# A recommender's embedding gather, transformer blocks and item product: three gather buffers, three output buffers, item loads in eight lots, stores of 64 rows

## What was changed

`emb` becomes three buffers of a pair each, used in turn by all pairs, so a gather waits for the add three pairs before. The output has three buffers in place of four. The 25 item loads go out in eight lots of 4 or 3, each after one more gathered pair (first step's second pair to fifth step's first). Each store is two transfers of 64 rows, and a drain waits for both.

```diff
-        emb = sb("emb", [P, U, W])
+        EMB = 3
+        emb = [sb(f"emb{i}", [P, 2, W]) for i in range(EMB)]
...
-        s_gath = pair("s_gath")
+        s_gath = [sem(f"s_gath{i}") for i in range(EMB)]
...
-        OUTS = 4
+        OUTS = 3
...
-            for g, many in enumerate(GROUPS):
-                sp.wait_ge(s_seq[1], g + 1)
+            for k, many in enumerate((4, 3, 3, 3, 3, 3, 3, 3)):
+                sp.wait_ge(s_seq[(k + 1) % 2], (k + 1) // 2 + 1)
                 for c in range(first, first + many):
-                    sp.dma_start(items[:, c, :], items_t[c]).then_inc(l_load[g], 16)
+                    sp.dma_start(items[:, c, :], items_t[c]).then_inc(l_load[c // GROUPS[0]], 16)
                 first += many
...
-                sp.dma_start(out[P * b:P * b + P, c * NC:c * NC + NC],
-                             ost[:, q % OUTS, :, :].rearrange("p h n -> p (h n)")).then_inc(l_st[q % OUTS], 16)
+                for h in range(2):
+                    r = P * b + D * h
+                    sp.dma_start(out[r:r + D, c * NC:c * NC + NC],
+                                 ost[D * h:D * h + D, q % OUTS, :, :].rearrange("p h n -> p (h n)")
+                                 ).then_inc(l_st[q % OUTS], 16)
...
-                if i > 0:
-                    pool.wait_ge(s_raw[p], i)
-                for u in (2 * p, 2 * p + 1):
+                g = PR * i + p
+                if g >= EMB:
+                    pool.wait_ge(s_raw[(g - EMB) % PR], (g - EMB) // PR + 1)
+                for e in range(2):
...
-                            out=emb[:, u, D * t:D * t + D], out_offset=None, in_=item_emb,
+                            out=emb[g % EMB][:, e, D * t:D * t + D], out_offset=None, in_=item_emb,
...
-                dve.wait_ge(s_gath[p], (i + 1) * (2 * T * 16))
+                dve.wait_ge(s_gath[(PR * i + p) % EMB], ((PR * i + p) // EMB + 1) * (2 * T * 16))
...
-                    act.wait_ge(l_st[q % OUTS], 16 * (q // OUTS))
+                    act.wait_ge(l_st[q % OUTS], 32 * (q // OUTS))
```

More of the change, by code:

```diff
@@ L357, in _ @@
             first = 0
-            for g, many in enumerate(GROUPS):
-                sp.wait_ge(s_seq[1], g + 1)
+            for k, many in enumerate((4, 3, 3, 3, 3, 3, 3, 3)):
+                sp.wait_ge(s_seq[(k + 1) % 2], (k + 1) // 2 + 1)
                 for c in range(first, first + many):
-                    sp.dma_start(items[:, c, :], items_t[c]).then_inc(l_load[g], 16)
+                    sp.dma_start(items[:, c, :], items_t[c]).then_inc(l_load[c // GROUPS[0]], 16)
                 first += many
+            assert first == CH
             for q in range(NT * CH):
@@ L365, in _ @@
                 sp.wait_ge(l_out, q + 1)
-                sp.dma_start(out[P * b:P * b + P, c * NC:c * NC + NC],
-                             ost[:, q % OUTS, :, :].rearrange("p h n -> p (h n)")).then_inc(l_st[q % OUTS], 16)
+                for h in range(2):
[3 more added lines that the diff above has]
+                                 ).then_inc(l_st[q % OUTS], 16)
             for i in range(OUTS):
-                sp.wait_ge(l_st[i], 16 * (NT * CH // OUTS))
+                sp.wait_ge(l_st[i], 32 * (len(range(i, NT * CH, OUTS))))
         @block.gpsimd
@@ L376, in gather @@
             def gather(i, p):
-                if i > 0:
-                    pool.wait_ge(s_raw[p], i)
-                for u in (2 * p, 2 * p + 1):
+                g = PR * i + p
+                if g >= EMB:
+                    pool.wait_ge(s_raw[(g - EMB) % PR], (g - EMB) // PR + 1)
+                for e in range(2):
                     for t in range(T):
-                        col = (i * U + u) * T + t
+                        col = (i * U + 2 * p + e) * T + t
                         pool.indirect_dma_start(
-                            out=emb[:, u, D * t:D * t + D], out_offset=None, in_=item_emb,
+                            out=emb[g % EMB][:, e, D * t:D * t + D], out_offset=None, in_=item_emb,
                             in_offset=bass.IndirectOffsetOnAxis(ap=idx[:, col:col + 1], axis=0),
-                        ).then_inc(s_gath[p], 16)
+                        ).then_inc(s_gath[g % EMB], 16)
             pool.wait_ge(s_idx, 1)
@@ L460, in pre_raw @@
             def pre_raw(i, p):
-                dve.wait_ge(s_gath[p], (i + 1) * (2 * T * 16))
+                dve.wait_ge(s_gath[(PR * i + p) % EMB], ((PR * i + p) // EMB + 1) * (2 * T * 16))
                 if i > 0:
                     dve.wait_ge(p_xT[p], i)
-                dve.tensor_tensor(tiles(seq, p), tiles(emb, p), pos_b, ALU.add).then_inc(s_raw[p], 1)
+                dve.tensor_tensor(tiles(seq, p), emb[(PR * i + p) % EMB][:, :, :].rearrange("p u (t f) -> p (u t) f", f=D), pos_b, ALU.add).then_inc(s_raw[p], 1)
             def pre_seq(i, p):
```

## The program it belongs to

```python
# B = 512 sequences, S = 64 tokens, D = 64 features, 25000 items, 2 blocks
seq = item_emb[input_ids] + pos_emb[None]            # gather of 32768 rows of 64 floats
seq = seq * mask                                     # mask = (input_ids != NUM_ITEMS)
for i in range(2):
    q = layernorm(seq, ln1_g[i], ln1_b[i])
    x = mha(q, seq, Wq[i], bq[i], Wk[i], bk[i], Wv[i], bv[i]) + q   # one head, causal
    res = layernorm(x, ln2_g[i], ln2_b[i])
    x = relu(res @ W1[i] + b1[i]) @ W2[i] + b2[i] + res
    seq = x * mask
seq_emb = layernorm(seq, lnf_g, lnf_b)[:, -1, :]     # the last token alone
return seq_emb @ out_item_emb.T                      # 512 x 25000 floats, 51.2 MB
```

## The kernel as it stood

| What | us |
|---|---|
| median of three runs | 599.2 (604.57, 599.2, 584.03) |
| the profiled execution, its time and span | 587.77, 586.0 |
| VectorE's adds of the first five gathered pairs start at | 28.1, 48.0, 78.8, 103.8, 128.3 |
| busy in 50 to 155 (105 us): TensorE, VectorE, ScalarE | 65.9, 57.7, 33.4 |
| busy in 200 to 300 (100 us): TensorE, VectorE, ScalarE | 88.8, 96.4, 60.6 |
| drains from 550.8 to 580.4 | 25 units |

### Its profile

How to read it: one execution, slowest core, us unless ns; L and a number is a source line. 1 busy time by engine, 2 the same in 40 slices (tenths; PEclk the granted TensorE clock), 3 DMA queues, 4 the chain that set the end, 5 groups by cost and what they waited for, 6 DMA issues and landing times.

```text
span 586.0 us, 15773 instructions
## 1 busy us (share of the span) xinstructions
PE 454.9 (78%) x6536; PEld 277.9 (47%) x6552; DVE 386.1 (66%) x986; ACT 325.8 (56%) x405; POOL 276.6 (47%) x262
## 2 busy tenths in 40 slices
PE   0014737581998997979999998899999999999683
PEld 0013437440675575566565446455664565434331
DVE  2726265864389999999999768958995657633100
ACT  0001512350257566456567865686687668787674
POOL 5777777787437777877777674700000000000000
PEclk9999955885588998998999989999999899999888
DMA  5657988899713324333237887962124226488798
GB/s 122 25 28 114 153 28 28 72 106 93 33 15 25 25 26 26 25 25 27 26 27 161 160 127 127 125 148 113 72 108 181 103 105 272 168 323 336 277 400 330
DMA packets 29110, 68.60 MB, mean 117 GB/s; under 512 B 8016, under 2 KB 11856, under 8 KB 29040
## 3 DMA queue, kind: packets, MB, share of 16 engines
q0 software_dynamic: 8192, 8.40, 31.4%
q1 hardware_dynamic: 20848, 59.19, 26.6%
HBM read 16.37 MB, written 51.20 MB: 115 GB/s over the span
## 4 chain that ended last, share of the span: by engine, by line
PE 38%; DVE 7%; ACT 4%; issue 3%; DMA 3%; ACTq 0%; DVEq 0%
PE dbl L1101 32%; PE dbl L1106 6%; DMA scores_out<-ost 3%; ACT ost L1003 2%; ACT FT L992 1%; DVE fin L735 0%; DVE fin L737 0%; DVE fin L739 0%; DVE seq2T L605 0%; DVE seq L537 0%; DVE zq L596 0%; DVE seq L534 0%; DVE st L611 0%; DVE offs L545 0%; DVE st L559 0%
## 5 line engine op out<-in xcount | busy, mean ns | idle before, releaser
L383 POOL DMA_INDIRECT emb<-item_emb,idx x256 | 275.1, 1074 | 105.5 <-issue 80.5
L1003 ACT ACTIVATE ost<-dbl 128x1000 f32<-128x1000 f32 x100 | 99.0, 1002 | 34.4 <-PE dbl L1101 29.4
L1101 PE MATMUL dbl<-items,FT 64*128 64x500 f32 x400 | 109.2, 643 | 10.1 <-ACT FT L992 4.5
L1106 PE MATMUL dbl<-ident,seq 128*128 128x128 f32 x256 | 39.7, 305 | 53.5 <-DVE seq L471 49.5
L1106 PEld LDWEIGHTS dbl<-ident,seq 128*128 128x128 f32 x256 | 32.3, 158 | 63.8 <-issue 38.3
L1101 PEld LDWEIGHTS dbl<-items,FT 64*128 64x128 f32 x400 | 34.4, 192 | 50.0 <-issue 41.3
L465 DVE TENSOR_TENSOR seq<-emb,pos 128x1024 f32<-128x1024 f32 x16 | 19.6, 1223 | 41.7 <-DMA emb<-item_emb,idx 41.7
L859 ACT ACTIVATE seqT<-dbl 128x1024 f32<-128x1024 f32 x16 | 16.4, 1024 | 51.0 <-PE dbl L1106 50.8
L1101 PEld LDWEIGHTS dbl<-halves,xT 128*128 128x128 f32 x256 | 36.3, 227 | 17.1 <-issue 16.9
L859 ACT ACTIVATE KT<-dbl,vec 128x1024 f32<-128x1024 f32 x32 | 35.3, 1107 | 15.2 <-PE dbl L1101 15.2
L1101 PE MATMUL dbl<-halves,xT 128*128 128x2 f32 x256 | 37.7, 278 | 3.1 <-DVE st L551 2.0
(11 more groups left out here) (168 smaller groups left out, 856.5 us busy)
## 6 DMA issues: line engine op xcount, KB each, us to landing
scores_out<-ost SPq DMA_DIRECT2D x100, 500.0 KB
items<-items_t SPq DMA_DIRECT2D x25, 250.0 KB
emb<-item_emb,idx POOLq DMA_INDIRECT x256
zq<-tri_c SPq DMA_DIRECT2D x1, 384.0 KB, 3.5
wbd<-weights SPq DMA_DIRECT2D x2, 160.0 KB, 4.0
diag<-diag_c SPq DMA_DIRECT2D x1, 256.0 KB, 3.5
KT<-ids_tok SPq DMA_DIRECT2D x1, 128.0 KB, 2.1
KT<-ids_last SPq DMA_DIRECT2D x2, 64.0 KB, 2.5
```

Source lines behind the costliest of these rows:

```text
L383: pool.indirect_dma_start(out=emb[:, u, D * t:D * t + D], out_offset=None, in_=item_emb, in_offset=bass.IndirectOffsetOnAxis(ap=idx[:, col ...
L1003: act.activation(ost[:, q % OUTS, :, :], home["L", j][:, :].rearrange("p (h n) -> p h n", h=2)[:, :, 0:NB], ACT.Copy).then_inc(l_out, 1)
L1101: return pe.matmul(o, l, r, start=start, stop=True, skip_group_check=True)
L1106: last = pe.transpose(bank[:, P * j:P * j + P], src[:, P * j:P * j + P], ident[:, :])
```

## Measured

Change in run time: +8.6%.

The changed kernel took 635.97 us (634.99 to 640.55, four runs) against 594.1 us before: 1.0858 times as long, 95% interval 1.0738 to 1.0979. The profiled execution took 634.99 us, its span is 632.4. Some executions of either kernel are slower as a whole, and the ratios compare only those near the kernel's fastest, so they are not the quotients of the medians. Measured twice more, later, it took 640.48 against 599.79 us, and on another chip 608.19 against 587.5: 1.0335 (1.0204 to 1.0465). So it is slower each time, by amounts that differ; this turns out to matter.

A forecast was written before the change was run, and what follows sets the result against it. It took data waits to bound the kernel until about 155 us, nearly full TensorE and VectorE until 500, then the product's drain. 599.2 - 12 (gather waits) - 10 (TensorE's stop) + 6 (output buffers) = 583 us, 567 to 599 in 8 of 10.

The forecast's parts named there:

- halving a store leaves its bytes the same: Output stores at the end: two half stores move the same bytes, so the split was given no cost or gain.
- a store's landing of 3.4 us: End drains: (1.0 + 3.4 + 0.1)/3 = 1.5 us per unit with three buffers, 0.25 more over 25 units: +6.
- the later waits for gathers: VectorE's 23.9 us of waits where 13, then 12 loads stand in the queues; half to go: -12.
- TensorE's 13 us stop: TensorE's 13.1 us stop in the load burst, read as instructions arriving behind loads; a quarter should remain: -10.
- the earlier start carries through to the end: After the first stretch: VectorE, nearly full afterwards, carries the earlier start through to the end.
- almost nothing: Third gather buffer alone: GpSimd's 21.8 us of waits for a free buffer come after 160 us, holding nobody up.
- The strongest way to a loss: Items still meet the gathers, the stop only moves, the end pays 8 us or more: 607 us; slower 0.10.

## Looking back

### Why the prediction was wrong

It said 583 us, 567 to 599, faster by over 2% with 0.55. Measured were 635.97 against 594.1 us. In the profiled executions 46.4 us were lost: 22.2 us between VectorE's last add of a gathered pair and the end, and 24.2 us before that add.

**The main cause, and the one that came every time: stores of 64 rows.** The prediction said that halving a store leaves its bytes the same and gave it nothing. That step failed. In one comparison on one chip the changed kernel took 608.19 us and the same kernel with stores of 128 rows put back 584.97, and the whole difference lies between the last add and the end (189.1 and 166.0 us). The half stores alone, put into the kernel before, cost it 16.7 us (605.22 against 588.48), with an end of 186.5 us in place of 165.0. The transfers are slower: the same 59.2 MB of loads and stores kept the 16 DMA engines 193 us (31.8% of 607.5) and not 156 (26.6% of 586.0). The last 25 units go at the pace of the stores: in the changed kernel a drain came each 1.88 us, and 1.25 us before. It is mostly the rows: cut into two transfers of all 128 rows and half the columns, the end took 171.2 us, against 186.0 on the same chip.

The Trainium skill, page "SBUF — State Buffer", section "Door 1: The DMA port swizzle", says that partitions 0 to 63 reach only 8 of the 16 ports on the DMA side, so that 64 rows get the bandwidth of 32. The traces agree in direction: the end moved some 265 GB/s with 64 rows and up to 400 GB/s before. It is not the half that follows from this section of the Trainium skill, and no run here shows why, nor that the ports are the reason.

**Three output buffers.** The prediction took a store's landing of 3.4 us as fixed and got 1.5 us per unit, +6 us. Alone they measured nothing: 587.72 against 588.48 us. The step that failed is the fixed landing: with fewer stores under way each landed in 2.8 us, and where the stores set the pace a unit still took 1.28 us. The last 25 drains did take 1.41 us each in place of 1.25, but the end came 4.2 us after the start of the last one and not 6.6. The landing time before was in part a queue of its own making.

**The loads in lots.** The prediction gave them 22 us: half of the later waits for gathers (12) and most of TensorE's 13 us stop (10). Alone they gave 15.2 us (573.25 against 588.48): the mechanism was right and the size two thirds. VectorE's waits for gathers fell by 7.8 us (41.7 to 33.9) and the stop vanished whole. What was wrong is that the earlier start carries through to the end: the sixth pair's add came 25.9 us sooner (142.6 against 168.5), of which 16.3 were left at the last add.

**The third gather buffer.** The prediction gave it almost nothing. No run had it alone. By elimination it took back what the lots had won: with lots, three gather and three output buffers and whole stores the kernel took 588.28 us, with lots alone 573.25 on the same chip, and three output buffers alone cost nothing; that they cost something beside the lots is not excluded. On another chip the changed kernel (608.19 us) stood 15.0 us above the kernel before with lots and half stores (593.18), from which it differs in the same two buffers. The traces place the loss between the thirteenth and fifteenth add: 83.0 us against 67.7 with lots alone, and 83.0 to 88.0 in three traces with the third gather buffer against 62.1 to 70.6 in five without it. There unpaused gathers and the first stores fill the queues (0.94 busy against 0.66 in 320 to 340 us) and TensorE stops for 6.3 and 5.6 us. That the gathers' lead causes these stops is argued from this, not shown. So even without the half stores the change gained nothing: that 588.28 and 584.97 us lie near the predicted 583 is luck, since the kernel before took 588.48 and 587.5 us beside them.

**The 24.2 us before the last add: for the most part TensorE waiting for instructions.** In the first measurement 14.2 of them were lost by the seventh pair, with TensorE stopped for 9.4 and 17.5 us; of the rest 6.0 lie between the thirteenth and the fifteenth add (72.4 against 66.3). What TensorE stopped for can be read from the DMA queue that the profile calls `instruction`, q8, which moves packets of 16 KB, 52 or 53 in a whole execution. In the eleven traces TensorE stood still 38 times for over 1.9 us, later than 55 us, without an engine that released it. Each time it went on 2.2 to 2.7 us after the start of such a packet; of all its multiplies from then on some 6% start at that distance. Around the longest stop, which ended at 184.07 us, these are the changed kernel's queues in the first measurement (packets, MB, share of 16 engines), from 145.2 to 181.6 us with no such packet, and the one from 181.6 to 184.0:

```profile
q0 software_dynamic: 826, 0.85, 78.1%
q1 hardware_dynamic: 364, 0.64, 5.8%
```

```profile
q8 instruction: 1, 0.02, 2.3%
```

The same kernel without the early loss had five of them from 145.2 to 181.6 us:

```profile
q8 instruction: 5, 0.08, 0.9%
```

So the prediction read TensorE's stop rightly as instructions that arrive late. That the gathers and loads hold them up is argued from the full queues, not shown: no row tells when a packet was asked for.

Why it came in the first measurement stays open in part. In a second measurement of the changed kernel it came again (tenth add at 267.5 us); in a third, on another chip, it did not (226.4 in place of 269.7), with the kernel unedited. So the half stores do not bring it by themselves. Six traces have the lots and the third gather buffer. Between 35 and 45 us the gathers run alone there, moving 26 to 28 GB/s; they kept the DMA engines 0.68, 0.71 and 0.77 busy in the three where the loss came and 0.35, 0.49 and 0.50 in the three where it did not. Three output buffers alone showed 0.68 as well and kept to the times of before, but without lots and third gather buffer. The three traces with the loss all have stores cut in two, the first of them issued at 322 us or later; no trace has whole stores beside such slow gathers. What slows the gathers is not known: on one chip that share lay between 0.35 and 0.68 in four kernels that gather alike up to there. On which chip the first measurement ran is not known either.

**The strongest way to a loss** that the prediction named, that loads would still meet the gathers, the stop only move and the end pay 8 us, came to 607 us. Its first half fits the first measurement, where the stop moved and grew; its second half had the right place and a third of the 22 us measured there, for another reason.

### What to carry to other kernels

Store from all 128 partitions: two transfers of 64 rows are not one of 128, and the place to see it is the queue's share of DMA time for the same bytes. Before pricing fewer buffers with a landing time from a trace, ask how many transfers were under way when it was read. Bursts of loads beside a gather are worth spreading, but a deeper gather buffer may let the gather meet the next burst, here the first stores. Where an engine stops and no other engine released it, look for the next packet of the instruction queue.

### What the runs showed that was not expected

- A whole store of 500 KB lands in 2.8 us with three buffers and in 3.4 to 4.2 with four, at nearly the same pace of units.
- Half stores cost SyncE's queue more as well: an issue took 0.332 us at the median for 128 rows and 0.597 for 64, and there are twice as many.
- TensorE stood still for 5.6 to 17.5 us in the middle of a loop without a wait in it, in stretches in which loads or stores met the gathers, and went on 2.2 to 2.7 us after the start of a 16 KB packet of the instruction queue. The changed kernel, unedited, had the longest of these stops, ending at 182 to 184 us, in two measurements (636 and 640 us) and not in a third (608 us).
- The gathers alone, at the same 26 to 28 GB/s, kept the DMA engines between 0.35 and 0.77 busy from one execution to another.
